# Feed-forward layer: first scores made one turn earlier, residual statistics behind the second scores, mean square on GpSimd

## What was changed

Three moves in the feed-forward layer. The product for the scores of tile 0 of a batch (`scores(.., 0)` on VectorE and on TensorE) is made at the end of the turn that projects q and k; on VectorE between the sums of experts 1 and 2, on TensorE between experts 2 and 3. The residual of attention and its statistics (`attended`) come behind the scores of tile 1 on VectorE. The mean square for the first RMS norm, three operations on 128x4, is made by GpSimd, and GpSimd takes the product with v of tile 0 (`values(mid, 0)`) ahead of the small powers. ScalarE takes its exponentials in an order that fits.

```diff
 POOL body
+                if mid:
+                    values(mid, 0)
                 if post:
                     pool.wait_ge(ms2_ready, post.count())
                     power(pool, r2[:, :], ms2[:, :], minus_half[:, :]).then_inc(r2_ready, 1)
...
                     pool.tensor_tensor(shift[:, :], minus_mean[:, :], rstd[:, :], ALU.mult).then_inc(shift_ready, 1)
-                if mid:
-                    values(mid, 0)
-                if pre:
-                    pool.wait_ge(ms_ready, pre.count())
+                    ms_link.round(pre)
+                    ms_link(pool.tensor_tensor(ms[:, :], rstd[:, :], rstd[:, :], ALU.mult))
+                    ms_link(pool.tensor_tensor(ms[:, :], ms[:, :], mv[:, :, 1], ALU.mult))
+                    ms_link(pool.tensor_tensor(ms[:, :], ms[:, :], rms_eps[:, :], ALU.add))
+                    ms_link.end()
                     power(pool, r1[:, :], ms[:, :], minus_half[:, :]).then_inc(r1_ready, 1)
 ACT body
                     act.activation(attnT[:, :], ps[:, TURN, :], ACT.Copy).then_inc(attnT_ready, 1)
+                if mid:
+                    exponentials(mid, 0)
+                if post:
                     act.wait_ge(r2_ready, post.count())
...
-                if mid:
-                    exponentials(mid, 0)
                 if post:
                     act.wait_ge(h2T_ps, post.count())
                     act.activation(h2T[:, :], ps[:, TURN, :], ACT.Copy, scale=g2[:, :]).then_inc(h2T_ready, 1)
+                if mid:
+                    exponentials(mid, 1)
+                if post:
                     act.wait_ge(lg_ready, post.count())
                     act.activation(lg[:, :, :], lg[:, :, :], ACT.Exp).then_inc(eg_ready, 1)
-                if mid:
-                    exponentials(mid, 1)
 DVE statistics, normalised
                 if mid:
-                    dve.wait_ge(z_ready, mid.count())
+                    dve.wait_ge(r1_ready, mid.count())
...
-            def normalised(n, mid):
-
-                if mid:
-                    dve.wait_ge(r1_ready, mid.count())
-                dve.wait_ge(rstd_ready, n.count())
-                link = pre_link
-                link(nc.vector.tensor_tensor(ms[:, :], rstd[:, :], rstd[:, :], ALU.mult))
-                link(nc.vector.tensor_tensor(ms[:, :], ms[:, :], mv[:, :, 1], ALU.mult))
-                nc.vector.tensor_scalar(ms[:, :], ms[:, :], RMS_EPS, None, ALU.add).then_inc(ms_ready, 1)
 DVE body
                 if mid:
-                    scores(mid, 0)
+                    less_maximum(mid, 0)
+                    scores(mid, 1)
                 if post:
                     attended(post)
                 if pre:
                     statistics(pre, mid)
                 if mid:
-                    less_maximum(mid, 0)
-                    scores(mid, 1)
-                if pre:
-                    normalised(pre, mid)
-                    pre_link.end()
-                if post:
-                    logits(post)
-                if mid:
                     less_maximum(mid, 1)
                     scores(mid, 2)
                 if post:
+                    logits(post)
+                if mid:
+                    weighted(mid, 0)
+                if post:
                     gates(post)
                 if mid:
-                    weighted(mid, 0)
                     less_maximum(mid, 2)
...
                 if post:
                     experts(post, 1)
+                if pre:
+                    scores(pre, 0)
+                if post:
                     experts(post, 2)
 PE body
                 if mid:
-                    scores(mid, 0)
+                    scores(mid, 1)
                 if post:
                     pe.wait_ge(h2_ready, post.count())
...
-                if mid:
-                    scores(mid, 1)
+                if mid:
+                    scores(mid, 2)
                 if post:
                     experts(post, 0)
-                if mid:
-                    scores(mid, 2)
                 if pre:
...
                 if post:
                     experts(post, 2)
+                if pre:
+                    scores(pre, 0)
+                if post:
                     experts(post, 3)
```

More of the change, by code:

```diff
@@ L607, in feed_forward @@
         b_q, bo, bg = sb("b_q", [P, DM]), sb("bo", [P, DM]), sb("bg", [P, EX])
-        minus_half = sb("minus_half", [P, NT])
+        minus_half, rms_eps = sb("minus_half", [P, NT]), sb("rms_eps", [P, NT])
         xt, xc, z, zb = sb("xt", [P, 2, NT, DM]), sb("xc", [P, 2, NT, DM]), sb("z", [P, NT, DM]), sb("zb", [P, 2, NT, DM])
@@ L628, in feed_forward @@
         xc_ready, var_ready, rstd_ready, shift_ready, z_ready = sem("xc_ready"), sem("var_ready"), sem("rstd_ready"), sem("shift_ready"), sem("z_ready")
-        ms_ready, r1_ready, h_ready, zb_ready = sem("ms_ready"), sem("r1_ready"), sem("h_ready"), sem("zb_ready")
+        ms_step, r1_ready, h_ready, zb_ready = sem("ms_step"), sem("r1_ready"), sem("h_ready"), sem("zb_ready")
         hT_ps, hT_ready, q_ps, down_ps, down_ready, kv_ps, qkv_ready = sem("hT_ps"), sem("hT_ready"), sem("q_ps"), sem("down_ps"), sem("down_ready"), sem("kv_ps"), sem("qkv_ready")
@@ L679, in _ @@
             link(pool.memset(down[LAT:LAT + 1, :], 1.0))
+            link(pool.memset(rms_eps[:, :], RMS_EPS))
             pool.memset(minus_half[:, :], -0.5).then_inc(consts_ready, 1)
@@ L683, in _ @@
             pool.sem_inc(xn_ready, 1)
+            ms_link = Chain(pool, ms_step, 3)
             def values(n, tb):
@@ L826, in _ @@
             last.then_inc(turned_ready, 1)
-            pre_link, mid_link, post_link = Chain(dve, pre_step, 4), Chain(dve, mid_step, 12), Chain(dve, post_step, 8)
+            pre_link, mid_link, post_link = Chain(dve, pre_step, 2), Chain(dve, mid_step, 12), Chain(dve, post_step, 8)
             def statistics(n, mid):
@@ L837, in statistics @@
                 nc.vector.tensor_scalar(var[:, :], mv[:, :, 1], LN_EPS, None, ALU.add).then_inc(var_ready, 1)
-            def normalised(n, mid):
-                if mid:
-                    dve.wait_ge(r1_ready, mid.count())
-                dve.wait_ge(rstd_ready, n.count())
-                link = pre_link
-                link(nc.vector.tensor_tensor(ms[:, :], rstd[:, :], rstd[:, :], ALU.mult))
-                link(nc.vector.tensor_tensor(ms[:, :], ms[:, :], mv[:, :, 1], ALU.mult))
-                nc.vector.tensor_scalar(ms[:, :], ms[:, :], RMS_EPS, None, ALU.add).then_inc(ms_ready, 1)
+                pre_link.end()
             def scores(n, tb):
                 if tb == 0:
-                    mid_link.round(n)
                     dve.wait_ge(q_ps, n.count())
@@ L862, in less_maximum @@
             def less_maximum(n, tb):
+                if tb == 0:
+                    mid_link.round(n)
                 dve.wait_ge(s_ps, n.count(NT, tb + 1))
@@ L927, in body @@
                 if mid:
-                    less_maximum(mid, 0)
-                    scores(mid, 1)
-                if pre:
-                    normalised(pre, mid)
-                    pre_link.end()
+                    less_maximum(mid, 1)
+                    scores(mid, 2)
                 if post:
@@ L935, in body @@
                 if mid:
-                    less_maximum(mid, 1)
-                    scores(mid, 2)
+                    weighted(mid, 0)
                 if post:
```

## The program it belongs to

```python
def _L0_ffn_ref(x, gamma1, Wq, bq, Wdown, bdown, Wup, bup, Wo, bo, gamma2, Wg, bg, We):
    # x: 16 x 512 x 128, H = 16 heads of HD = 8, L = 64, E = 8 experts
    h = _rmsnorm(x, gamma1)
    q = (h @ Wq + bq).reshape(b, t, H, HD)
    kv = ((h @ Wdown + bdown) @ Wup + bup).reshape(b, t, H, 2 * HD)
    k, v = jnp.split(kv, 2, axis=-1)
    att = jnp.einsum('bthd,btgd->bthg', q, k) / np.sqrt(HD)
    att = jax.nn.softmax(att, axis=-1)
    out = jnp.einsum('bthg,btgd->bthd', att, v).reshape(b, t, D)
...
```

## Where the time went without the edit

| | before |
|---|---|
| median of 3 runs | 6054.69 us |
| profiled execution, its own time | 6054.7 us |
| its span in the profile | 6053.0 us |
| VectorE (DVE) busy | 4417.0 us, 73% |
| GpSimd (POOL) busy | 4060.5 us, 67% |
| TensorE (PE) busy | 4880.9 us, 81% |
| ScalarE (ACT) busy | 3637.0 us, 60% |
| clock granted to TensorE, share of full speed | 0.925 |

### Profiler output for the unedited kernel

The page is one execution under the profiler, slowest core; times in us unless marked ns, Lnnn a source line. Parts: engine busy times, 40 slices in busy tenths (PEclk is TensorE's granted clock), DMA queues, the critical chain, the costliest instruction groups (busy, mean ns, idle before and its releaser), DMA issues. The chain is left out here.

```text
span 6053.0 us, 115430 instructions
## 1 busy us (share of the span) xinstructions
PE 4880.9 (81%) x33372; PEld 2626.5 (43%) x33372; DVE 4417.0 (73%) x7003; ACT 3637.0 (60%) x6520; POOL 4060.5 (67%) x3243
## 2 busy tenths in 40 slices
PE   5777777768777499977999999999999995767777
PEld 2333333245554233333444444444444443545554
DVE  6999999968887444445777777777777774668887
ACT  5666666624443266556777777777777774624444
POOL 5666666646565222227999999999999994645655
PEclk8999999989898699988999999999999997888988
DMA  0000000000000223332111111111111114400000
GB/s 15 8 7 7 7 7 7 4 20 11 14 10 9 87 85 89 91 98 57 30 30 32 34 37 31 31 30 30 31 35 36 31 31 93 113 22 12 13 14 7
DMA packets 564263, 205.12 MB, mean 34 GB/s; under 512 B 405881, under 2 KB 533051, under 8 KB 563515
## 3 DMA queue, kind: packets, MB, share of 16 engines
q1 hardware_dynamic: 561410, 194.55, 12.9%
q10 hardware_dynamic: 2304, 4.22, 0.2%
HBM read 110.51 MB, written 92.07 MB: 33 GB/s over the span
## 5 line engine op out<-in xcount | busy, mean ns | idle before, releaser
L1526 POOL TENSOR_TENSOR rc_faded<-rc_state,rc_dc 128x768 f32<-128x768 f32 (+1 forms) x2048 | 2128.4, 1061 | 139.1 <-ACT rc_state L1619 26.4
L1559 DVE TENSOR_TENSOR rc_arg<-rc_faded,rc_ps 128x768 f32<-128x768 f32 (+1 forms) x2048 | 1397.8, 683 | 597.7 <-PE rc_ps L1650 597.7
L1619 ACT ACTIVATE rc_state<-rc_arg 128x768 f32<-128x768 f32 (+1 forms) x2048 | 1177.6, 621 | 553.0 <-DVE rc_arg L1559 553.0
L302 POOL TENSOR_TENSOR ss_prod<-ss_state,ss_c_all 128x512 f32<-128x512 f32 x512 | 647.1, 1282 | 412.7 <-ACT ss_c_all L325 335.7
L1650 PE MATMUL rc_ps<-rc_delta,rc_kt 32*128 32x256 f32 x8192 | 734.8, 427 | 184.3 <-DVE rc_delta L1549 109.9
L692 POOL TENSOR_TENSOR f_pv<-f_s,f_v 128x2048 f32<-128x2048 f32 x128 | 576.4, 4503 | 203.8 <-ACT f_s L743 202.1
L1641 PE MATMUL rc_ps<-rc_state,rc_kq 128*32 128x256 f32 x8208 | 654.0, 391 | 0.5 <-ACT rc_state L1619 0.5
L416 DVE TENSOR_TENSOR_SCAN ss_state<-ss_dA,ss_ps 128x512 f32<-128x512 f32 x512 | 619.1, 1212 | 0.5
L972 PE MATMUL f_ps<-f_qk,f_ident 128*128 128x256 f32 x2048 | 542.6, 425 | 70.1 <-DVE f_qk L857 68.2
L1659 PE MATMUL rc_ps<-rc_ident 128*128 128x128 f32 x3072 | 547.2, 301 | 0.0
L1659 PEld LDWEIGHTS rc_ps<-rc_ident 128*128 128x128 f32 x3072 | 400.5, 190 | 317.9 <-issue 317.9
(11 more groups left out here) (254 smaller groups left out, 7936.2 us busy)
## 6 DMA issues: line engine op xcount, KB each, us to landing
sq_d<-rc_delta SPq DMA_DIRECT2D x2048, 8.0 KB
rc_vc<-v_d SPq DMA_DIRECT2D x408, 64.0 KB, 2.3
v_d<-pr_parts SPq DMA_DIRECT2D x384, 64.0 KB
po_s<-sq_d SPq DMA_DIRECT2D x128, 128.0 KB, 3.3
rc_kc<-k_d SPq DMA_DIRECT2D x35, 256.0 KB, 2.6
rc_qc<-q_d SPq DMA_DIRECT2D x35, 256.0 KB, 2.9
rc_dc<-d_d SPq DMA_DIRECT2D x34, 256.0 KB, 3.3
f_xt<-x SPq DMA_DIRECT2D x32, 256.0 KB, 2.9
```

Source lines behind the costliest of these rows:

```text
L302: pool.tensor_tensor(prod[:, k % RP, :], state[:, k % RS, :], c_all[:, n % RC, :], ALU.mult).then_inc(prod_ready, 1)
L1526: pool.tensor_tensor(faded[:, h, c0:c1].rearrange("p (g v) -> p g v", v=RV), state[:, h, c0:c1].rearrange("p (g v) -> p g v", v=RV), bc(dc ...
L1559: nc.vector.tensor_tensor(arg[:, h, c0:c1].rearrange("p (b w) -> p b w", b=n), faded[:, h, c0:c1].rearrange("p (b w) -> p b w", b=n), ps[: ...
L1619: act.activation(state[:, h, COLS[p][0]:COLS[p][1]], arg[:, h, COLS[p][0]:COLS[p][1]], ACT.Tanh).then_inc(state_ready, 1)
```

## Measured

New time over old: 1.0092, so slower.

The changed kernel takes 6111.19 us (median of 4 runs, 6103.96 to 6119.27) against 6056.39 us (4 runs of the kernel before): a ratio of 1.0092, 95% interval 1.0079 to 1.0105, 54.8 us more by the medians. The profiled execution took 6113.56 us, its span is 6111.9 us.

The account below looks back on a forecast made before the run. A turn was taken as a 43.0 us chain through all engines, none full. Body 0.3 us shorter and tail 1.2 us longer gave 0.9 us a turn, 27 us in thirty, halved: 6068 us, range 5980 to 6105 us.

Parts of the forecast that it names:

- The direction: Whole kernel: slower by over 0.2%, chance 0.43, against 0.38 for faster and 0.19 for within 0.2%.
- the two new holds: GpSimd's products of tiles 0 and 1 hold VectorE about 2 us at the residual's statistics, 3.4 us at the logits' subtraction.
- the sum of a turn: Followed engine by engine: body 0.3 us shorter, tail 1.2 us longer, so 0.9 us a turn, 27 us in thirty, halved.
- A turn is a chain of 43.0 us, in about thirty turns: Feed-forward turns in two layers: a chain through all engines, none full, 43.0 us each, about thirty touched.
- The product for the next batch lands in a hole of VectorE: VectorE's product for tile 0 lands in a 1.84 us hole ahead of the third experts' sum.
- The scores of tile 0 leave the head of the turn: Head of the turn: removes 2.28 us of VectorE and at least 3.72 us of TensorE.
- The square of rstd was held by GpSimd; two others will be: VectorE's square, 2.92 us beside a GpSimd product, leaves; residual statistics (about 2 us) and logits' subtraction (3.4 us) become held.
- The end of the turn costs 1.2 us: TensorE puts 3.72 us of scores ahead of the last experts, delaying the next turn by about 1.2 us.
- The other side: Logits' subtraction not held: turn drops about 3 us, 90 us less, 5965 us; faster by over 0.2% had chance 0.38.

## Looking back

### Why the prediction was right or wrong

The prediction forecast a slightly slower kernel, 6068 us with 5980 to 6105 us as its range, and gave slower a chance of 0.43; the kernel takes 6111.19 us instead of 6056.39 us. The direction and the two new holds were right. What failed is the sum of a turn, 0.45 us longer, where about 1.8 us were measured.

**The main cause** is that GpSimd now takes its long product with v for tile 0 (4.5 us) ahead of the small powers, and that of tile 1 with it just before VectorE subtracts the maximum of the logits. That subtraction has two SBUF inputs, and in the traces VectorE did not finish it beside the product: it is held until the product ends. It takes 3.41 us in the mean, 0.32 us before, with ScalarE's normalising of the next batch waiting behind it. With this subtraction alone given a PSUM input the changed kernel took 6016.1 us, 95 us less; the turn fell from 45.10 to 41.50 us, and the stretch that holds the subtraction from 9.91 to 6.39 us. With GpSimd's product of tile 0 alone put back behind the powers it took 5996.9 us, 114 us less. The same PSUM edit in the kernel before won nothing (ratio 1.0002), so it is the hold that costs, directly and through TensorE's clock (below).

**The second cause** is the order at the end of a turn, where TensorE makes scores of the next batch ahead of the last experts. With that alone undone the changed kernel took 6037.4 us, 74 us less. Either repair is larger than the whole loss, and their gains do not add up.

**A turn is a chain of 43.0 us, in about thirty turns.** Right: the mean of the 14 full turns of the second feed-forward layer was 42.99 us before. The 28 full turns of both layers together became 50.5 us longer, most of the loss.

**The product for the next batch lands in a hole of VectorE.** Right: in the turn looked at it starts right behind the second experts' sum, and the 1.84 us of idle time ahead of the third are gone.

**The scores of tile 0 leave the head of the turn.** They do, but the head became no shorter. From the transposes of attention to the scaling of the residual it took 7.65 us before and 11.47 us after. VectorE now makes the product of tile 1 there, of the same 2.28 us, ahead of the residual. Of the 3.82 us that came on top, 1.94 us go when GpSimd's product of tile 0 is put back behind the powers (9.53 us), and 1.81 us when the order of the last experts is undone (9.66 us); no run had both.

**The square of rstd was held by GpSimd; two others will be.** Right, and nearly to the number: about 2 us was foreseen for the first statistics operation of the residual and 3.4 us for the logits' subtraction; the means are 1.91 us and 3.41 us. The Trainium skill, page "SBUF — State Buffer", section "Who interferes with whom", has the rule: a VectorE instruction with two SBUF inputs contends with a GpSimd instruction that reads SBUF, and "Issue order, not op shape, decides who blocks." The trace agrees: in the turn looked at, GpSimd had started first both times and each held operation ended within 0.05 us of the end of its product, and the same subtraction with one input in PSUM took 0.19 us in the middle of one.

The two holds are not worth the same. With the small statistics operations of the residual given PSUM inputs as well, the changed kernel took 5985.3 us, only 31 us less than with the subtraction's alone, because the power that needs them stands behind the same GpSimd product in any case. A hold costs what waits behind it, not its length. The old hold of 2.75 us on the square of rstd was followed by an idle wait of 1.72 us for TensorE in the turn looked at, which would explain that its removal bought little; no run isolates it.

**The end of the turn costs 1.2 us.** Mis-sized. It was priced as the delay of the last experts on TensorE only. With that order alone undone the turn went from 45.10 to 42.46 us, so the order costs 2.64 us: 0.61 us at the end, 0.2 us in the middle, and 1.81 us in the head of the next turn. There the late mixture delayed VectorE's last sum, and with it VectorE's own next pieces (the residual starts 5.80 us behind the transposes, 3.98 us with the order undone) and GpSimd's output of the batch, which stands ahead of the product of tile 0, for which the power waits. That link to the next turn was missed.

**The sum.** This is the step that failed. The body of a turn was put at 0.3 us shorter and its end at 1.2 us longer. Measured, the end grew by 0.87 us, and the rest of the turn grew by 1.3 us: 3.82 us more in the head, 2.53 us less behind it. So it was the body that was forecast with the wrong sign. The 0.9 us were then halved, because the sample turn (43.76 us) is longer than the mean one (42.99 us). Nothing shows that half of a difference survives in a mean turn. That a turn of 43.76 + 0.9 = 44.7 us comes near the measured 45.1 us is no proof that the correction should have gone the other way. Unhalved, the forecast would have been 27 us more, half of what was measured.

**TensorE's clock** did not enter the prediction. The granted clock of single turns was mostly 0.89 to 0.90 before and went from 0.85 to 0.92 after (most at 0.89). In one changed turn the scores of tile 1 took 6.49 us on TensorE, and those of tile 0 of the next batch, at the full clock, 3.72 us. An estimate from the spread of the turns: from the scaling of the next batch to its end a changed turn takes 22.5 us in the first full turn of each layer, the only one with the full clock through all of that, and 23.7 us in the mean of the others, so the clock costs it some 1.2 us; before the change that part is steady, and the stretch ahead of it takes 10.8 us at its fastest and 11.6 us in the mean, so at least 0.8 us. The clock would then make some 0.4 of the 2.17 us between the two, the smaller part. No run isolated it, and it moves with the edits: of the 3.6 us a turn that the PSUM input won, 0.8 to 1.2 us are of this kind by a like estimate.

**The other side** was 5965 us, 90 us less, if the subtraction were not held. With that one hold removed the kernel took 6016.1 us, 37 us under the kernel before, because the losses in the head stay. Without either hold, in the changed order, it took 5985.3 us, and with the experts' order undone too, 5968.9 us. With these repairs, or with GpSimd's product put back (5996.9 us), the change is worth 1.0 to 1.5%; the order of GpSimd and that of the last experts took it away.

### What to carry to other kernels

Before moving a long GpSimd operation that reads SBUF, list the VectorE operations with two SBUF inputs that will fall inside it, however small (here 128x4 and 128x32), and price each by what waits behind it; a PSUM input for one of the two, or another place for the long operation, takes the hold away. When one turn is followed against a sample turn, check the difference against turns of every length that the trace shows before it is scaled. Follow a delay at the end of a pipelined turn through the head of the next: here two thirds of it showed there (1.81 of 2.64 us).

### What the runs showed of the hardware that was not expected

With both holds gone and the experts' order undone, a turn with the same work took 38.2 us at a granted clock of 0.96 or 40.9 us at 0.92. In the second layer the slower turn, once it had come, stayed for the rest of the layer; in the first layer turns of 38.2, 38.2, 42.5 and 41.5 us (clock 0.96, 0.96, 0.88, 0.92) followed each other again and again. With both holds gone and the order as changed, and with GpSimd's product put back instead, turns settled at 40.9 to 41.1 us and 0.92 too. Two edits that won 126 us (both holds gone) and 74 us (experts' order) apart won 142 us together.

Not every GpSimd instruction holds a two-input VectorE operation. In the kernel before, the logits' subtraction ran in 0.19 us at 1618.65, inside this power on GpSimd:

```profile
1618.39 1.01 POOL L127 TENSOR_TENSOR f_r<-f_ms,f_minus_half 128x4 f32<-128x4 f32 x1 [0.50 <-DVE f_ms L847]
```

It did so in 28 of the 32 turns. In two others it fell inside the long product and took 2.12 and 2.24 us, in the unchanged kernel. Spans of GpSimd are rough in the profile, so this shows no more than that a power of this size did not hold it.
